# A recommendation tower with pairwise bilinear products: the low half of the split inputs made on GpSimd instead of VectorE

## The edit

In chunk 0 VectorE still makes x_lo. From chunk 1 on GpSimd makes it: ahead of the gathers that fill a landing slot anew it waits for x_hi of the two that last lay in that slot, subtracts, and counts a semaphore of its own, on which TensorE waits at the first contraction of that two. The last four twos are subtracted behind the last gathers.

```diff
+        lo_made_pool = sem("lo_made_pool")
...
+            def split_two(n):
+                pool.wait_ge(hi_made, n + 1)
+                pool.tensor_tensor(x_lo[:, n % X_SLOTS, :], xt[:, n % M, :], x_hi[:, n % X_SLOTS, :].bitcast(F32),
+                                   op=ALU.subtract).then_inc(lo_made_pool, 1)
+
             for c in range(CHUNKS):
                 pool.wait_ge(ids_loaded[c], 16)
                 for m in range(M):
                     n = c * M + m
                     if n >= LANDING:
                         pool.wait_ge(transposed, n - LANDING + 1)
+                        if n - LANDING >= M:
+                            split_two(n - LANDING)
                     for a in range(2):
                         for t in range(TILES):
                             pool.indirect_dma_start(
...
+            for n in range(CHUNKS * M - LANDING, CHUNKS * M):
+                split_two(n)
...
                 if s == first_step(mb):
-                    pe.wait_ge(lo_made, c * M + mb + 1)
+                    if c == 0:
+                        pe.wait_ge(lo_made, mb + 1)
+                    else:
+                        pe.wait_ge(lo_made_pool, (c - 1) * M + mb + 1)
...
-                        split_two(cc, m)
+                        if cc == 0:
+                            split_two(cc, m)
```

## What the kernel has to compute

```
e  = stack([tbl_f[ids[:, f]] for f in range(32)], axis=1)     # [2048, 32, 64], gathered rows, float32
row, col = triu_indices(32, k=1)                              # 496 pairs of fields
z  = einsum('bni,oni,bno->bn', e[:, row], K, e[:, col])       # [2048, 496], K is [64, 496, 64]
h  = relu(concat([z, dense_ctx], 1) @ W_top1 + b_top1)        # [2048, 512]
h  = relu(h @ W_top2 + b_top2)                                # [2048, 256]
y  = h @ W_top3                                               # [2048, 1]
```

## Baseline

| | |
|---|---|
| median of 3 runs | 853.68 us (852.64 to 854.83) |
| the profiled execution's own time | 852.04 us, span 850.2 us |
| mean granted clock of TensorE | 0.989 of full speed |
| busy: TensorE matmuls | 761.5 us, 90% |
| busy: VectorE | 677.7 us, 80% |
| busy: GpSimd | 496.8 us, 58% |
| busy: ScalarE | 131.6 us, 15% |

### One profiled run, no edit

One profiled execution on the slowest core, in us unless ns is written; L12 is line 12 of the kernel. 1 busy time (PEld: TensorE's weight loads), 2 busy tenths in 40 slices (PEclk: granted clock), 3 DMA queues, 4 the chain that ended last, 5 costly groups with the idle time before them and its releaser, 6 DMA issues.

```text
span 850.2 us, 13581 instructions
## 1 busy us (share of the span) xinstructions
PE 761.5 (90%) x5680; PEld 410.3 (48%) x5680; DVE 677.7 (80%) x623; ACT 131.6 (15%) x209; POOL 496.8 (58%) x518
## 2 busy tenths in 40 slices
PE   0257999999999999999999999999999999989997
PEld 0134444454545454454554444545444444445885
DVE  3556878888988888899988888989888888996321
ACT  3511110010121110001210101001210000112542
POOL 6777777774677777744777777546777760000000
PEclk9979999999999999999999999999999999999999
DMA  7611111111111111110111111111111134001000
GB/s 244 199 25 27 28 40 27 38 28 27 25 40 27 40 30 40 28 30 16 40 27 27 43 28 41 21 29 24 40 27 40 28 87 175 14 1 58 5 0 1
DMA packets 28821, 36.44 MB, mean 43 GB/s; under 512 B 13396, under 2 KB 13908, under 8 KB 28760
## 3 DMA queue, kind: packets, MB, share of 16 engines
q0 software_dynamic: 16384, 16.81, 9.3%
q1 hardware_dynamic: 12376, 18.76, 6.5%
HBM read 31.33 MB, written 4.33 MB: 42 GB/s over the span
## 4 chain that ended last, share of the span: by engine, by line
PE 71%; POOL 10%; issue 8%; DVE 8%; ACT 3%; DMA 1%; DVEq 0%; ACTq 0%
PE t_ps L291 34%; PE z_ps L302 25%; POOL landing L258 10%; DVE product L469 7%; PE x_ps L274 4%; ACT x_hi L384 2%; PE t_ps L331 2%; PE t_ps L333 2%; PE t_ps L332 2%; PE t_ps L347 1%; PE t_ps L346 1%; PE t_ps L345 1%; ACT xt L379 0%; DVE w_lo L475 0%; DMA landing<-tbl,ids_sb 0%
## 5 line engine op out<-in xcount | busy, mean ns | idle before, releaser
L469 DVE TENSOR_TENSOR product<-t_ps,xt 128x1024 f32<-128x1024 f32 x512 | 593.5, 1217 | 33.8 <-PE t_ps L291 30.1
L258 POOL DMA_INDIRECT landing<-tbl,ids_sb x512 | 496.1, 969 | 201.8 <-issue 152.8
L291 PE MATMUL t_ps<-x_hi,k_split 64*128 64x512 f32 x2048 | 351.8, 421 | 27.0 <-DVE product L469 25.7
L291 PEld LDWEIGHTS t_ps<-x_hi,k_split 64*128 64x128 f32 x2048 | 176.0, 188 | 177.5 <-DVE product L469 142.5
L302 PE MATMUL z_ps<-product,selector 128*32 128x512 f32 x2048 | 246.5, 598 | 1.3 <-DVE product L469 1.2
L291 PE MATMUL t_ps<-x_lo,k_split 64*128 64x512 f32 x1024 | 204.3, 394 | 0.0
L379 ACT ACTIVATE xt<-x_ps 128x512 f32<-128x512 f32 x64 | 38.3, 598 | 613.1 <-PE x_ps L274 613.1
L302 PEld LDWEIGHTS z_ps<-product,selector 128*32 128x32 f32 x2048 | 53.4, 109 | 125.1 <-issue 83.7
L291 PEld LDWEIGHTS t_ps<-x_lo,k_split 64*128 64x128 f32 x1024 | 98.2, 187 | 22.2
L460 DVE TENSOR_TENSOR x_lo<-xt,x_hi 128x512 fp32r<-128x512 f32 x64 | 44.4, 694 | 77.2 <-ACT x_hi L384 76.4
L274 PE MATMUL x_ps<-identity,landing 128*128 128x128 f32 x256 | 44.5, 300 | 54.6 <-DMA landing<-tbl,ids_sb 54.6
(11 more groups left out here) (27 smaller groups left out, 128.9 us busy)
## 6 DMA issues: line engine op xcount, KB each, us to landing
xt<-kern SPq DMA_DIRECT2D x16, 512.0 KB, 4.8
landing<-tbl,ids_sb POOLq DMA_INDIRECT x512, 2.4
z_scratch<-z_stage SPq DMA_DIRECT2D x16, 256.0 KB, 2.0
z_raw<-z_scratch SPq DMA_DIRECT2D x4, 1024.0 KB, 10.3
z_scratch<-dense_t SPq DMA_DIRECT2D x64, 2.0 KB
w_raw<-w SPq DMA_DIRECT2D x1, 1024.0 KB, 5.7
w_raw<-w SPq DMA_DIRECT2D x1, 512.0 KB, 6.9
ids_sb<-ids SPq DMA_DIRECT2D x4, 64.0 KB, 2.2
```

What stands on the lines that cost most here:

```text
L258: pool.indirect_dma_start(out=landing[:, n % LANDING, t, a, :], out_offset=None, in_=tables[2 * m + a][:, :], in_offset=bass.IndirectOffse ...
L291: last = pe.matmul(t_ps[:, g % T_SLOTS, half, :], k_split[rows, s, part, :], x[rows, slots[half], :], start=first, stop=final)
L469: dve.tensor_tensor(product[:, g % PRODUCT_SLOTS], t_ps[:, g % T_SLOTS], factor, op=ALU.mult)\
```

## Expected

The prediction took TensorE to set the time in the middle chunks, stopped by late x_lo from GpSimd. To the time before it added 3 x 28 = 84 us, less perhaps 4 us: 934 us, 80% between 914 and 956.

## Timing with the edit

The edit cost 9.1% of the run time.

The change makes the kernel slower: 930.86 us (median of 4 runs, 929.85 to 933.52) against 853.93 us (median of 4) before, a ratio of 1.0907 with a 95% interval of 1.0878 to 1.0935. That is 77 us more. The profiled execution took 933.52 us, the longest of the four; its span is 931.7 us, and TensorE's mean granted clock fell from 0.989 to 0.944.

A forecast was written before the change was run, and what follows sets the result against it.

The forecast's parts named there:

- That TensorE sets the pace, and that x_lo behind the gathers would stop it: Middle chunks: TensorE is busy in nearly every slice; it would wait for x_lo at a pair's first contraction.
- The price of the subtraction on GpSimd, 1.3 us with its wait: GpSimd, per subtraction of 512 columns with two inputs: estimated 1.1 to 2.2 us, counted as 1.3 with its wait.
- The tenth x_lo of a chunk (m = 9) 28 us late: Chunk 1: the tenth subtraction ends near 327 us, while TensorE wants that tile near 299, so 28 us late.
- the 11.4 counted: GpSimd time per landing slot in us: its gathers plus one subtraction of 1.3 with its wait.
- GpSimd catches up within the chunk, and each of three chunks pays afresh: Later pairs lie 13 us and more apart, so the backlog clears; chunks 1, 2 and 3 cost 3 x 28 = 84 us.
- VectorE's freed time gives back 4 us: VectorE loses 48 subtractions of 0.69 us; perhaps 4 us returns where waits for products remain.
- The other way out that was named: GpSimd subtractions slip into idle time between slots, saving up to three quarters of 25.7 us; faster by over 0.3%: chance 0.04.

## Afterwards

### Why the prediction was right, and where its terms were off

The main cause of the slowdown is GpSimd's order of work. In the early part of each of chunks 1, 2 and 3 the subtraction of a two stands behind the eight gathers of the slot before, a slot takes 11.16 us, and in the kernel before TensorE took a new x_lo every 4 to 11.5 us there (made at 240.4, 244.4, 250.8, 258.9, 267.9 and 279.4 us of its span). With half the gathers left out from chunk 1 on, the changed kernel took 830.15 us instead of 930.86, while the same cut left the kernel before at 853.39 us. The gathers cost nothing where they were; the loss comes from x_lo standing behind them.

- **That TensorE sets the pace, and that x_lo behind the gathers would stop it**: right. After the change TensorE waited 74.4 us for x_lo, 17 times, before the change 0.8 us. With the same subtraction done by GpSimd for nobody, and x_lo from VectorE, the kernel took 870.35 us: the wait for x_lo, not the added work, is most of the loss.
- **The price of the subtraction on GpSimd, 1.3 us with its wait**: right, 1.285 us by itself, against 0.692 us on VectorE, a factor of 1.86. The Trainium skill, page GPSIMD Engine Reference, section 3.1, has 4497 against 2293 ns for a two-input add of 2048 columns, a factor of 1.96; the trace agrees closely. But the pass is the smaller part: with only 8 of the 512 columns subtracted, in 0.21 us each, the kernel still took 900.18 us.
- **The tenth x_lo of a chunk (m = 9) 28 us late**: right in size, in part by luck. In chunk 1 it ended at 327.3 us of the span. TensorE wanted it in the kernel before at 297.0 us, and chunk 1 began 2.0 us later after the change, so 28.3 us. Two errors of about 2 us each cancel in the 28: a slot took 11.16 us and not the 11.4 counted, so the tenth x_lo was ready 1.6 us sooner in the chunk than forecast, and it was also wanted sooner, at 297.0 and not at 299 us. And TensorE did not stand for the tenth: the last wait of each chunk was the one for m = 7, whose x_lo came 28.9 us late in chunk 1 by the same count (ready at 305.0, wanted before the change at 274.0).
- **GpSimd catches up within the chunk, and each of three chunks pays afresh**: right. From m = 11 on GpSimd idles again before its subtractions (1.90 us, then 4.59 us), and the three chunks grew by 26.8, 26.8 and 27.7 us.
- **VectorE's freed time gives back 4 us**: too small, the step that was mis-sized. From the transpose of m = 10 on chunk 1 ran 3.3 us faster, chunk 2 also 3.3 us and chunk 3 up to its last transpose 2.5 us, 9 us in all, and TensorE's waits for products fell from 25.7 to 3.9 us. Up to the wait for m = 7 the freed time could give nothing, as GpSimd set the pace there. With half the gathers left out, where x_lo came in time, its worth was 23.2 us (830.15 against 853.39).
- **Not foreseen: TensorE's clock.** Its mean fell from 0.989 to 0.944, and TensorE's busy time rose by 27 us, but by the trace most of this does not lengthen the kernel. The clock fell around the waits for x_lo, where GpSimd set the time. Only after the last wait, which ended at 305.1 us in chunk 1, is there a loss: TensorE ran at half clock up to about 311 us, and from the first contraction of m = 7 to the transpose of m = 8 it took 6.2 us where it had taken 3.6. From there to the first contraction of m = 9 it was 1.6 us faster than before (17.8 against 19.4 us), which goes with VectorE's freed time. So it reached the tenth x_lo at 329.1 us, when that had been ready since 327.3 us, 1.8 us. The early part of the chunk grew by 28.3 + 1.8 = 30.1 us.

The sum forecast was 3 x 28 - 4 = 80 us; the medians differ by 77 us, the two traced executions by 81.5. Two misses of about 5 us each lie on opposite sides and cancel, which is luck: the clock (three times 1.8 us, if the other chunks lost as much as chunk 1) and the freed time (9 us and not 4).

The other way out that was named, subtractions that slip into GpSimd's idle time and a kernel of about 835 us, did not come about: in the early part of a chunk GpSimd had no idle time. With four gathers a slot in the changed kernel, the subtractions came 6.2 us apart there, x_lo was in time, and it took 830.15 us. Whether another order of GpSimd's work gains as much with all eight gathers, no run shows.

### What to carry to other kernels

Before work is moved to an engine that is 58% busy, look at the stretch where its result is wanted, not at the average: here that engine started eight gathers a slot, one every 1.25 us, without a pause in the first part of each chunk (only 0.94 us of each counts as busy), and whatever is put into its queue comes out behind them. Compare the time between two results in its order of work (11.16 us) with the time between two uses, and let the worst run of uses give the delay. Time freed on another engine counts only outside the stretch that the new wait sets.

### What the runs showed of the hardware

A GpSimd subtraction took longer when it started while VectorE was in a subtraction of its own, both with two operands from SBUF. In a run where VectorE made x_lo as before the change and GpSimd did the same subtraction for nobody, that of m = 0 started on VectorE and 0.12 us later on GpSimd; the timelines of VectorE and of GpSimd in that run, chunk 1 (start, duration):

```profile
225.32 0.69 DVE L472 TENSOR_TENSOR x_lo<-xt,x_hi 128x512 fp32r<-128x512 f32 x1
```

```profile
225.44 1.72 POOL L255 TENSOR_TENSOR landing<-xt,x_hi 128x512 f32<-128x512 f32 x1 [4.19 <-ACT x_hi L396]
...
237.47 1.29 POOL L255 TENSOR_TENSOR landing<-xt,x_hi 128x512 f32<-128x512 f32 x1
```

GpSimd took 1.72 us instead of 1.29 us, VectorE its usual 0.69 us; it was the same at m = 0 of chunks 2 and 3 (1.73 and 0.69 us). Beside VectorE's products, which take one operand from PSUM, GpSimd kept its 1.27 to 1.31 us. The Trainium skill, page GPSIMD Engine Reference, section 1, says that the SBUF interfaces are shared with VectorE and names instructions with two SBUF inputs as a case of contention; these rows agree, and in these three places GpSimd, which had started second, alone paid.

The gathers show it too. In the kernel before the change, from 215 us of its span on, every gather that started 0.18 to 0.37 us after a VectorE subtraction of x_lo held GpSimd for 1.14 to 1.33 us, and every gather that started outside such a subtraction for 0.94 to 0.95 us. After the change VectorE makes no x_lo from chunk 1 on, and from 240 us on no gather took more than 0.96 us.

TensorE's clock went to half (0.50, 1.2 of 2.4 GHz) in the wait of 4.47 us for the x_lo of m = 7 in chunk 1, which ended at 305.13 us of the changed kernel's span. From then on TensorE worked without a gap, and in the stretch from 312 us the clock was full again (each row: stretch, length, busy us of TensorE, its weight loads, VectorE, ScalarE, GpSimd; granted clock, DMA share, GB/s):

```profile
303.00:306.00 3.00, 0.87 (x4) 0.84 (x6) 0.00 (x0) 0.00 (x0) 2.83 (x3) 0.71 0.11 22
306.00:309.00 3.00, 3.00 (x18) 1.50 (x20) 1.23 (x1) 0.00 (x0) 2.08 (x4) 0.50 0.14 27
309.00:312.00 3.00, 3.00 (x22) 0.73 (x14) 1.23 (x1) 0.00 (x0) 2.39 (x3) 0.66 0.15 33
312.00:315.00 3.00, 3.00 (x24) 2.04 (x24) 2.07 (x2) 1.09 (x2) 2.37 (x4) 1.00 0.11 22
```
